# Graph network on one core: the running maxima of the attention pass in a PSUM bank, one bank for the transposes back

## The diff under test

`running`, the result of the forward scan of the maxima, becomes a single buffer in PSUM. Its last column is copied into a small SBUF tile `ends` of two buffers, from which the next scan takes its start and `fall` its value. `ps_b`, through which the three heads are turned back, goes from two banks to one, and each turn waits for the copy of the turn before it.

```diff
--- before.py
+++ after.py
@@ -681,7 +681,7 @@
         flags = s.sb("flags", [SH, BUFS, KINDS, PER * P], BF16)
         total = s.sb("total", [P, 2, PER, SH])
         logit = s.sb("logit", [P, BUFS, PER, SH])
-        running = s.sb("running", [SH, 2, PER * P])
+        ends = s.sb("ends", [SH, 2, 1])
         top = s.sb("top", [SH, 2, PER * P])
         fall = s.sb("fall", [SH, BUFS, 1])
         factor = s.sb("factor", [SH, BUFS, 1])
@@ -702,12 +702,13 @@
         ps_t = s.ps("ps_t", [P, 512])
         ps_r = s.ps("ps_r", [P, 2, PER * P])
         ps_d = s.ps("ps_d", [SH, PER * P])
-        ps_b = s.ps("ps_b", [P, 2, PER * P])
+        ps_b = s.ps("ps_b", [P, PER * P])
+        running = s.ps("running", [SH, PER * P])
         ps_e = s.ps("ps_e", [P, 512])
         names = ("logit_ready", "logit_t", "running_ready", "top_ready", "fall_ready", "factor_ready", "top_t", "factor_t", "arg_ready", "weight_ready", "top_taken")
         logit_ready, logit_t, running_ready, top_ready, fall_ready, factor_ready, top_t, factor_t, arg_ready, weight_ready, top_taken = (s.sem(n) for n in names)
-        names = ("scaled_ready", "rows_t", "weight_t", "entry_ready", "run_ready", "run_d_ready", "back_t", "back_d_t", "back_ready", "back_d_ready", "total_ready", "factor_in", "pick_ready", "zeroed", "cleared", "emptied", "chain", "counted", "written")
-        scaled_ready, rows_t, weight_t, entry_ready, run_ready, run_d_ready, back_t, back_d_t, back_ready, back_d_ready, total_ready, factor_in, pick_ready, zeroed, cleared, emptied, chain, counted, written = (s.sem(n) for n in names)
+        names = ("scaled_ready", "rows_t", "weight_t", "entry_ready", "run_ready", "run_d_ready", "back_t", "back_d_t", "back_ready", "back_d_ready", "total_ready", "factor_in", "pick_ready", "zeroed", "cleared", "emptied", "ends_ready", "chain", "counted", "written")
+        scaled_ready, rows_t, weight_t, entry_ready, run_ready, run_d_ready, back_t, back_d_t, back_ready, back_d_ready, total_ready, factor_in, pick_ready, zeroed, cleared, emptied, ends_ready, chain, counted, written = (s.sem(n) for n in names)
         ahead = [s.sem(f"ahead{turn}") for turn in range(2)]
         rows_in, keep_in, flags_in, stored = ([s.sem(f"{n}{b}") for b in range(BUFS)] for n in ("rows_in", "keep_in", "flags_in", "stored"))
         last = PER * P - 1
@@ -790,7 +791,7 @@
                     act.wait_ge(stored[b], (r + 1) * 16)
                     for hd in range(HEADS):
                         act.wait_ge(back_t, items(c, hd))
-                        nc.scalar.copy(back[:, b, :, hd * D:(hd + 1) * D], ps_b[:, (b * HEADS + hd) % 2, :].rearrange("p (u w) -> p u w", w=D)).then_inc(back_ready, 1)
+                        nc.scalar.copy(back[:, b, :, hd * D:(hd + 1) * D], ps_b[:, :].rearrange("p (u w) -> p u w", w=D)).then_inc(back_ready, 1)
                     act.wait_ge(top_taken, upto(c))
                     nc.scalar.copy(back[:, b, :, HEADS * D + HEADS:HEADS * D + 2 * HEADS], top_e[:, b, :].rearrange("p (u w) -> p u w", w=HEADS))
                     act.wait_ge(back_d_t, upto(c))
@@ -820,8 +821,8 @@
                     c, r, b = now
                     for hd in range(HEADS):
                         pe.wait_ge(run_ready, items(c, hd))
-                        pe.wait_ge(back_ready, items(c, hd, 2))
-                        to_channels(nc, ps_b[:, (b * HEADS + hd) % 2, :], run[:, b % 2, hd, :], m.ident[:, :]).then_inc(back_t, 1)
+                        pe.wait_ge(back_ready, items(c, hd, 1))
+                        to_channels(nc, ps_b[:, :], run[:, b % 2, hd, :], m.ident[:, :]).then_inc(back_t, 1)
                     pe.wait_ge(run_d_ready, upto(c))
                     pe.wait_ge(back_d_ready, upto(c, 1))
                     pe.nop(nofuse=True)
@@ -871,10 +872,10 @@
                     link(nc.vector.tensor_copy(pick[:, hd, st * D:(st + 1) * D], m.ident[0:SH, st * HEADS + hd:st * HEADS + hd + 1].broadcast_to([SH, D])))
             dve.sem_inc(pick_ready, 1)
             link(nc.vector.memset(back[:, :, :, HEADS * D:SW], 0.0))
-            link(nc.vector.memset(running[:, 1, last:last + 1], -BIG))
+            link(nc.vector.memset(ends[:, 1, :], -BIG))
             link(nc.vector.memset(run[:, 1, :, last:last + 1], 0.0))
             link(nc.vector.memset(run_d[:, 1, last:last + 1], 0.0))
-            for sem in (logit_ready, running_ready, top_ready, fall_ready, arg_ready, factor_in, top_taken, entry_ready, run_d_ready):
+            for sem in (logit_ready, running_ready, ends_ready, top_ready, fall_ready, arg_ready, factor_in, top_taken, entry_ready, run_d_ready):
                 dve.sem_inc(sem, BUFS)
             dve.sem_inc(scaled_ready, HEADS * BUFS)
             dve.sem_inc(run_ready, HEADS * BUFS)
@@ -912,17 +913,20 @@
                     c, r, b = now
                     dve.wait_ge(logit_t, upto(c))
                     dve.wait_ge(flags_in[b], (r + 1) * (16 * STREAMS))
-                    dve.wait_ge(running_ready, upto(c, 1))
-                    nc.vector.tensor_tensor_scan(running[:, b % 2, :], flags[:, b, RESET, :], ps_z[:, :],
-                                                 running[:, (b + 1) % 2, last:last + 1], ALU.add, ALU.max).then_inc(running_ready, 1)
+                    dve.wait_ge(ends_ready, upto(c, 1))
+                    dve.wait_ge(top_ready, upto(c, 1))
+                    nc.vector.tensor_tensor_scan(running[:, :], flags[:, b, RESET, :], ps_z[:, :],
+                                                 ends[:, (b + 1) % 2, :], ALU.add, ALU.max).then_inc(running_ready, 1)
                     dve.wait_ge(running_ready, upto(c))
+                    dve.wait_ge(fall_ready, upto(c, 1))
+                    nc.vector.tensor_copy(ends[:, b % 2, :], running[:, last:last + 1]).then_inc(ends_ready, 1)
                     dve.wait_ge(top_t, upto(c, 2))
-                    nc.vector.tensor_tensor_scan(top[:, b % 2, ::-1], flags[:, b, END, ::-1], running[:, b % 2, ::-1],
+                    nc.vector.tensor_tensor_scan(top[:, b % 2, ::-1], flags[:, b, END, ::-1], running[:, ::-1],
                                                  -BIG, ALU.add, ALU.max).then_inc(top_ready, 1)
                     dve.wait_ge(top_ready, upto(c))
                     dve.wait_ge(factor_ready, upto(c, BUFS))
 
-                    nc.vector.tensor_scalar(fall[:, b, :], running[:, (b + 1) % 2, last:last + 1], top[:, b % 2, 0:1], 0.0, ALU.subtract, ALU.min).then_inc(fall_ready, 1)
+                    nc.vector.tensor_scalar(fall[:, b, :], ends[:, (b + 1) % 2, :], top[:, b % 2, 0:1], 0.0, ALU.subtract, ALU.min).then_inc(fall_ready, 1)
                 if now := stage(k, j, 2):
                     c, r, b = now
                     dve.wait_ge(factor_t, upto(c))
```

## What the kernel has to compute

```python
xs = (x @ lin_w).reshape(N, H, C)                    # H, C = 3, 64
logits = a_src[src] + a_dst[dst] + a_edge
logits = jnp.where(logits >= 0, logits, NEG_SLOPE * logits)
lmax = jax.ops.segment_max(logits, dst, num_segments=N)
ex = jnp.exp(logits - lmax[dst])
denom = jax.ops.segment_sum(ex, dst, num_segments=N)
alpha = ex / denom[dst]
msgs = alpha[:, :, None] * xs[src]
out = jax.ops.segment_sum(msgs, dst, num_segments=N)
return out.reshape(N, H * C) + gat_bias
```

## Baseline

| | before |
|---|---|
| median time of 3 runs | 8515.46 us |
| the profiled execution's own time | 8517.54 us |
| its span | 8515.8 us |
| mean granted TensorE clock | 0.682 of full |
| TensorE matmul busy | 4210.9 us (49%) |
| VectorE busy | 4721.1 us (55%) |
| ScalarE busy | 801.0 us (9%) |
| GpSimd busy | 5079.8 us (60%) |

### Profiler output for the unedited kernel

How to read it: one execution, slowest core, us unless ns; L and a number is a source line. 1 busy time by engine, 2 the same in 40 slices (tenths; PEclk the granted TensorE clock), 3 DMA queues, 4 the chain that set the end, 5 groups by cost and what they waited for, 6 DMA issues and landing times. The chain is left out here.

```text
span 8515.8 us, 83427 instructions
## 1 busy us (share of the span) xinstructions
PE 4210.9 (49%) x22218; PEld 2706.1 (32%) x22218; DVE 4721.1 (55%) x8402; ACT 801.0 (9%) x2312; POOL 5079.8 (60%) x5062
## 2 busy tenths in 40 slices
PE   2046666444444444424000599944444444436999
PEld 1035555333333333313000244522222222222224
DVE  4569999888888888866950000023333333325554
ACT  0011221111111111101000000011111111110000
POOL 3777777777777777777777200057777777761000
PEclk9767776566656665655555799956666666668998
DMA  3146665222222222210000688824333334333332
GB/s 116 52 147 222 222 222 180 80 76 78 75 75 78 78 76 74 81 42 1 0 0 0 233 318 316 307 74 106 104 105 107 104 104 107 104 86 117 121 115 75
DMA packets 448097, 974.52 MB, mean 114 GB/s; under 512 B 162374, under 2 KB 248158, under 8 KB 427607
## 3 DMA queue, kind: packets, MB, share of 16 engines
q1 hardware_dynamic: 283616, 842.76, 26.9%
q0 software_dynamic: 162448, 119.90, 9.1%
q10 hardware_dynamic: 1872, 9.84, 0.3%
HBM read 598.99 MB, written 373.05 MB: 114 GB/s over the span
## 5 line engine op out<-in xcount | busy, mean ns | idle before, releaser
L733 POOL DMA_INDIRECT ga_rows<-table,all_src x1568 | 1627.3, 1038 | 537.0 <-issue 459.4
L117 POOL DMA_INDIRECT adj<-gr_value,gr_cell x1568 | 1563.4, 997 | 487.5 <-issue 483.1
L1226 POOL DMA_INDIRECT em_rows<-table,em_index x1568 | 1480.5, 944 | 486.6 <-issue 449.6
L112 DVE TENSOR_SCALAR_CACHE_REDUCE gr_same<-gr_key,gr_query 128x784 bf16<-128x784 f32 (+31 forms) x1568 | 1179.5, 822 | 8.4 <-DVE go_y L1161 0.2
L1311 PE MATMUL li_acc<-li_adj,li_parts 128*64 128x512 f16 (+1 forms) x5733 | 673.9, 371 | 782.0 <-DMA li_adj<-adj 760.7
L1210 PE MATMUL ga_ps_r<-all_ident,ga_scaled 128*128 128x128 f32 x2352 | 568.6, 411 | 904.5 <-DVE ga_run L905 904.5
L1662 DVE TENSOR_TENSOR_SCAN em_run<-em_flags,em_run,em_ps_m 128x512 f32<-128x512 bf16 x196 | 250.7, 1279 | 1336.6 <-PE em_ps_m L1643 1336.6
L905 DVE TENSOR_TENSOR_SCAN ga_run<-ga_keep,ga_entry,ga_ps_r 128x512 f32<-128x512 bf16 x588 | 727.1, 1269 | 95.8 <-PE ga_ps_r L1210 58.3
L1210 PEld LDWEIGHTS ga_ps_r<-all_ident,ga_scaled 128*128 128x128 f32 x2352 | 463.4, 219 | 992.4 <-issue 977.0
L1210 PE MATMUL em_ps_r<-all_ident,em_rows 128*128 128x128 f32 x784 | 218.5, 434 | 1120.1 <-DMA em_rows<-table,em_index 1120.1
L1311 PEld LDWEIGHTS li_acc<-li_adj,li_parts 128*64 128x64 bf16 x5733 | 343.7, 109 | 1110.8 <-DVE li_parts L1392 782.5
(11 more groups left out here) (342 smaller groups left out, 6159.7 us busy)
## 6 DMA issues: line engine op xcount, KB each, us to landing
li_adj<-adj SPq DMA_DIRECT2D x147, 1632.0 KB, 8.8
sums_heads<-ga_back SPq DMA_DIRECT2D x196, 800.0 KB, 4.0
adj<-ga_empty SPq DMA_DIRECT2D x84, 952.0 KB, 4.5
filled<-ga_zeros SPq DMA_DIRECT2D x196, 256.0 KB
em_fill<-filled SPq DMA_DIRECT2D x196, 256.0 KB, 3.2
em_flags<-flags SPq DMA_DIRECT2D x392, 128.0 KB, 3.5
sums<-em_back SPq DMA_DIRECT2D x196, 256.0 KB, 2.1
dt_adj<-adj SPq DMA_DIRECT2D x49, 896.0 KB, 4.7
```

Of the source, the lines that this page charges most:

```text
L112: return nc.vector.tensor_scalar(self.same[:, slot, 0:upto], self.key[:, run, 0:upto], self.query[:, run, at], 0.0, ALU.is_equal, ALU.add, ...
L117: return pool.indirect_dma_start(d["adj"], bass.IndirectOffsetOnAxis(self.cell[:, run, e:e + 1], 0), self.value[:, run, e:e + 1], None)
L733: pool.indirect_dma_start(rows[:, b, u * TW:(u + 1) * TW], None, d["table0"], bass.IndirectOffsetOnAxis(m.src[:, c * U + u:c * U + u + 1], ...
L1226: pool.indirect_dma_start(rows[:, b, slot(u) * D:(slot(u) + 1) * D], None, table, bass.IndirectOffsetOnAxis(index[:, b, u:u + 1], 0)).then ...
```

## Timing with the edit

About level: a run takes 0.39% less time than it did.

| | before | after |
|---|---|---|
| median time | 8514.15 us (6 runs, 8493.35 to 8523.39) | 8476.05 us (6 runs, 8473.84 to 8482.61) |
| ratio after / before | | 0.9961, 95% interval 0.9947 to 0.9976 |
| span of the profiled execution | 8515.8 us | 8476.0 us |
| mean granted TensorE clock | 0.682 | 0.662 |
| GpSimd busy | 5079.8 us | 4964.1 us |

The kernel is 0.39% faster, 38 us. The two traces place it by the start of the backward scans (`ga_top`), one a chunk. A "period" is the distance of two of them. In the rows PE is TensorE, DVE VectorE, ACT ScalarE and POOL GpSimd; how long a GpSimd DMA "took" is the length of its instruction on POOL.

A forecast was written before the change was run, and what follows sets the result against it. VectorE was taken to set the pace in the attention pass's first 84 chunks, GpSimd in the last 112. Sum: 8515.5 + 18 + 21 - 47 = 8507.5 us; predicted 8507 us, 8462 to 8560 in 8 cases of 10.

The forecast's parts named there:

- The late gain: Last 112 chunks: with running maxima in PSUM, the tops scan stops holding GpSimd up; 0.42 us a chunk, 47 us gained.
- GpSimd sets the pace late: Last 112 chunks of the attention pass: GpSimd sets the pace, its gathers waiting for nothing but their own issue.
- VectorE's losses there are free: Last 112 chunks: what VectorE and ScalarE lose costs nothing, as GpSimd doesn't wait for them.
- VectorE's own loss in the early stage: First 84 chunks: an added copy like the 142 ns one plus 80 ns for two scans; 0.22 us a chunk, 18 us.
- The bank's loss in the early stage: First 84 chunks: one bank delays ScalarE's exponential in about half, and PE's row transposes with it; 0.25 us a chunk, 21 us.
- Adding the two losses: First 84 chunks: VectorE's 18 us and the single bank's 21 us add up to 39 us lost.
- The strongest way to slower: Exponential 0.8 us late in every early chunk, product scans halve the late gain: 8577 us; slower by over 0.2%: chance 0.30.

## Afterwards

### Why the prediction was right, and where its terms were off

The forecast was 8507 us with faster as the likeliest side, as the small difference of an early loss and a late gain; measured were 8476 us. The main cause of the gain is the one that was forecast: the backward scan no longer holds GpSimd's DMAs up, 65.3 us before and 0 after in the late stage. The loss in the early stage exists too. But the size was missed: a change of -8 us was forecast and -38 us measured, because the gain was put too low (47 us for a stage that got 60 us shorter) and the loss too high (39 us for 26). Both errors point the same way, and the range held them only because it was almost 100 us wide.

**The late gain: right, mis-sized.** The prediction said that the backward scan, whose two inputs lay in SBUF, held a GpSimd DMA up, that this would stop with `running` in PSUM, and that it was worth 0.42 us a chunk or 47 us. This is the main cause of the measured outcome. The trace shows the hold-up at 0.586 us a chunk before (in 100 of 100 chunks) and none after, with the period down from 19.81 to 19.21 us, 60 us over the stage. With `running` put back into SBUF and all else kept, the late period was 20.04 us and the kernel 0.32% slower than before (ratio 1.0032, 1.0020 to 1.0044). One more scan in each late chunk cost 46.6 us more when it read two SBUF tiles than when it read one SBUF tile and PSUM. The size was low because 0.42 was taken from two long DMAs, 0.87 and 0.30 us over the usual 0.95, and put nearer the lower; a count over 100 chunks would have given 0.586. Also, the hold-up itself isn't a constant: in another execution of the kernel before it was 0.755 us a chunk.

**That GpSimd sets the pace late and VectorE's losses there are free: right.** The gathers still wait for nothing but issue. VectorE's wait for gathered rows, 2.36 us a late chunk, went to 1.73, and with a whole extra scan of 1.18 us from PSUM in each late chunk the period was 19.08 us, no longer than the 19.21 without it.

**VectorE's own loss in the early stage: too high.** The prediction had 0.22 us a chunk, 18 us, as a 142 ns copy plus 80 ns for slower scans. The copy is indeed 145 ns long, but it overlaps its neighbours, and the scans hardly changed: the forward one went from 1242 to 1250 ns in the median, the backward one from 1211 to 1198. From the scans to `fall`, the subtraction right behind them, VectorE's work grew by 0.08 us, 7 us over the stage. This is the term of the early loss that was mis-sized.

**The bank's loss in the early stage: right, the way there only in part.** The prediction had 21 us, because ScalarE's exponential of the factor would come late behind the copies out of the one bank, in about half of the chunks. With the bank alone changed the early stage grew by 17.7 us, and the idle time ahead of the exponential fell to well under half (157.4 to 61.3 us between 500 and 1400 us). The exponential started right behind the last copy in 16 of 72 early chunks with the bank alone, in 21 of 72 in the changed kernel and in none before, fewer than the half that was assumed; its mean start slipped by 0.12 and 0.21 us a chunk. PE's matmuls of the factor, for which the next scans wait, then start 0.75 us after the end of `fall` with the bank alone and 0.80 in the changed kernel, instead of 0.65. That is a little under half of what the way from `fall` to the next scans lost (3.75 to 3.97 us with the bank alone, 4.05 in the changed kernel). Nearly all of the rest is that these matmuls themselves took longer: 1.08 to 1.11 us a chunk in the two traces of before, 1.19 with the bank alone, 1.23 in the changed kernel. This the prediction did not have. The granted clock of the stage, a mean between the levels of 1.2 and 2.4 GHz, was lower there, 0.71 and 0.68 instead of 0.74. That the clock carries this part fits the rows but was not isolated, and why the stage got less of the higher clock stays open.

**Adding the two losses: it holds.** Bank alone 17.7 us and VectorE's own work 7 us make 25 us, and the early stage lost 26. A kernel with two banks restored and `running` in PSUM seems to say otherwise, as its early stage still took 970.6 us against 972.9. But it has a delay of its own: VectorE's three small instructions behind `fall`, for which TensorE waits, end 0.12 us later than in any other kernel, an estimated 10 us over the stage, although the exponential is never late there. So it doesn't show what the bank costs in the changed kernel.

**The strongest way to slower** had a 0.8 us delay in every early chunk and half the gain lost to the products of rows and weights. The early period grew by 0.33 us (11.18 to 11.51 over 72 early chunks), and the products, which also read two SBUF tiles, took back only 0.06 us a late chunk (0.314 to 0.371).

Sum by what was measured: +26 early, -60 late, -6 outside the pass, which no part of the change explains (the stretch behind the last backward scan took 4887 to 4899 us in the eight traces, 4891 and 4893 in the two of before): -40 us of span, -38 us of median time.

### What to carry to other kernels

Where GpSimd issues gathers back to back and sets the pace, look for VectorE instructions with two SBUF inputs that run beside them, and for DMAs that end a fixed time after those instructions end; moving one input to PSUM frees GpSimd even when VectorE gets no faster. Size such a hold-up over a hundred repetitions, not two, since it depends on where in the scan the DMA starts. And when one part of a change is undone to price it, look whether the new kernel has a delay that neither of its parents has: the kernel with two banks restored hid what the second bank saved behind 0.12 us a chunk of its own.

### What the runs showed of the hardware

- A 6-partition backward scan of 512 columns, 1.21 us on VectorE, held GpSimd's indirect DMAs of 128 rows up to 1.83 us against 0.945, although it touches 6 partitions. They ended 0.75 to 0.82 us after the scan in 100 of 100 chunks; 38 DMAs that were under way when the scan began were not held up (0.94 to 0.95 us).
- The same scan with one input in PSUM, 1.18 to 1.21 us, held none up in 100 chunks. A scan that writes to PSUM took 1250 ns against 1242 ns to SBUF; one that reads PSUM in reverse took 1198 ns, against 1203 with its input put back in SBUF and 1211 in the kernel before (medians).
- Two traces of the same kernel differed by 20 us in the late stage by hold-ups alone: 65.3 or 82.5 us by the backward scan, 34.8 or 37.1 us by the products.
- Without it GpSimd's DMAs run ahead in the early stage, where the gathers wait for VectorE: their idle time up to the end of `ga_scaled` grew from 51.5 to 126.0 us between 500 and 1400 us. There the freed time was worth nothing: with `running` put back in SBUF, and the hold-up with it, the early stage took 971.3 us against 972.9.
